# Last stage of a graph and expert kernel: six of eight blocks of A times rows by one Strassen level in 64-column stationaries

**Trace summary.** How to read it: one execution, slowest core, us unless ns; L and a number is a source line. 1 busy time by engine, 2 the same in 40 slices (tenths; PEclk the granted TensorE clock), 3 DMA queues, 4 the chain that set the end, 5 groups by cost and what they waited for, 6 DMA issues and landing times.

```text
span 1013.0 us, 12547 instructions
## 1 busy us (share of the span) xinstructions
PE 988.2 (98%) x3610; PEld 532.2 (53%) x3618; DVE 345.9 (34%) x1322; ACT 310.1 (31%) x601; POOL 178.6 (18%) x216
## 2 busy tenths in 40 slices
PE   8999999999999999999998999979999999999997
PEld 5555555555555444444443688624555454555554
DVE  6323223323323344334434586571121111211114
ACT  4644645645541000000001254232313223132231
POOL 4110010010010122121222165541010110100101
PEclk9999999999999999999999999999999999999999
DMA  9995675366104798888876278279879797797650
GB/s 365 423 413 195 260 318 240 133 291 271 62 0 167 304 338 306 307 308 303 327 278 262 81 241 271 79 211 392 301 286 355 277 367 276 271 372 269 259 167 21
DMA packets 64466, 262.54 MB, mean 259 GB/s; under 512 B 8836, under 2 KB 24904, under 8 KB 52102
## 3 DMA queue, kind: packets, MB, share of 16 engines
q1 hardware_dynamic: 61254, 257.16, 67.1%
q0 software_dynamic: 2864, 4.39, 1.3%
q10 hardware_dynamic: 272, 0.13, 0.0%
HBM read 243.85 MB, written 20.01 MB: 260 GB/s over the span
## 4 chain that ended last, share of the span: by engine, by line
PE 91%; DVE 3%; ACT 2%; issue 2%; DVEq 1%; DMA 1%; POOL 1%; another core or an unknown queue 1%; ACTq 0%; POOLq 0%; SPq 0%
PE PA L1611 22%; PE PA L1631 22%; PE PA L1860 21%; PE O L1806 3%; PE O L1923 3%; PE O L1680 3%; PE T L1943 2%; PE SR L1923 1%; PE O L1652 1%; PE SM L1923 1%; PE PA L1589 1%; PE O L1642 1%; PE O L1901 1%; ACT U L727 1%; PE T L1932 1%
## 5 line engine op out<-in xcount | busy, mean ns | idle before, releaser
L1860 PE MATMUL PA<-ring,S 128*128 128x512 f32 x512 | 235.0, 599 | 4.6 <-issue 3.5
L1631 PE MATMUL PA<-ring,S 128*128 128x512 f32 x512 | 229.8, 595 | 0.9 <-DVE S L968 0.5
L1611 PE MATMUL PA<-ring,U 128*128 128x512 f32 x512 | 226.7, 595 | 0.1
L1611 PEld LDWEIGHTS PA<-ring,U 128*128 128x128 f32 x512 | 94.8, 190 | 106.6 <-issue 106.5
L1631 PEld LDWEIGHTS PA<-ring,S 128*128 128x128 f32 x512 | 95.4, 190 | 101.8 <-issue 98.7
L1860 PEld LDWEIGHTS PA<-ring,S 128*128 128x128 f32 x512 | 92.5, 191 | 104.3 <-issue 100.1
L647 ACT ACTIVATE work<-ring 128x2048 int8<-128x2048 f32 x64 | 122.3, 1910 | 9.2 <-issue 4.9
L904 POOL DMA_INDIRECT y_d<-R,work x40 | 45.3, 1132 | 50.0 <-DVE R L1386 40.5
L795 ACT ACTIVATE work<-T,work 128x64 f32<-128x64 f32 x112 | 29.1, 311 | 64.6 <-PE T L1932 52.1
L892 POOL DMA_INDIRECT disp_d<-work x32 | 31.9, 998 | 96.2 <-DVE work L1308 88.9
L937 POOL DMA_DIRECT2D out_x<-work x7 | 5.9, 837 | 232.7 <-DVE work L1559 232.7
(11 more groups left out here) (262 smaller groups left out, 1053.6 us busy)
## 6 DMA issues: line engine op xcount, KB each, us to landing
ring<-in_adj_cols SPq DMA_DIRECT2D x52, 2048.0 KB, 8.8
ring<-in_adjT_cols SPq DMA_DIRECT2D x32, 2048.0 KB, 9.0
ring<-w_d SPq DMA_DIRECT2D x128, 256.0 KB, 3.7
ring<-in_adj_cols SPq DMA_DIRECT2D x8, 1024.0 KB, 12.6
ring<-in_Wr SPq DMA_DIRECT2D x4, 2048.0 KB, 9.4
w_d<-ring SPq DMA_DIRECT2D x8, 1024.0 KB
work<-in_w SPq DMA_DIRECT2D x16, 256.0 KB
disp_d<-U SPq DMA_DIRECT2D x4, 650.0 KB, 19.5
```

The source lines that it names most:

```text
L1611: mm = nc.tensor.matmul(out_T[:, :], X[:, t * D:(t + 1) * D], ring[slot][t // HT][:, (t % HT) * BW:(t % HT + 1) * BW], start=n == 0, stop= ...
L1631: mm = nc.tensor.matmul(PA[k % 2][:, :], S[:, t * D:(t + 1) * D], ring[slot][t // HT][:, (t % HT) * BW:(t % HT + 1) * BW], start=t == 0, s ...
L1860: mm = nc.tensor.matmul(PA[slot][:, :], S[:, t * D:(t + 1) * D], ring[1][t // HT][:, (t % HT) * BW:(t % HT + 1) * BW], start=t == 0, stop= ...
```

**Timings so far.**

| what | value |
|---|---|
| time, median of 3 | 1009.59 us (1009.29 to 1010.35) |
| the profiled execution | 1014.73 us, span 1013.0 us |
| TensorE busy | 988.2 us (98%) |
| VectorE busy | 345.9 us (34%) |
| ScalarE busy | 310.1 us (31%) |
| GpSimd busy | 178.6 us (18%) |
| mean granted TensorE clock | 0.995 |
| products of the last stage (L1860), busy | 235.0 us, from 667 to 988 us of the span |
| VectorE in 740 to 780 us of the span | 5.83 of 40 us |
| DMA engines in 740 to 780 us | 84% busy, 310 GB/s |

**Task.**

```python
# 1: x = x + L0_gnn(layernorm(x), adj)          two graph layers, two products with adj
# 2: x = x + L0_ffn(layernorm(x))               top-1 of 8 experts with capacity
x = x + L1_gnn(layernorm(x), adj)
x = x + L1_ffn(layernorm(x))

def L1_gnn(input, A):
    return A @ (input * W)                       # 4096x4096 times 4096x128

def L1_ffn(x):
    h = relu(x @ Wi.T + bi)                      # 128 -> 256
    for l in range(2):
        shared = h @ Ws[l].T + bs[l]
        routed = h @ Wr[l, e].T + br[l, e]       # e = route_id of the row's segment of 64
        h = relu(shared + routed + h)
    return h @ Wo.T + bo                         # 256 -> 128
```

**Modification.** Blocks 1 to 6 are computed by one level of Strassen's scheme (in the form with seven products). The rows S are cut by tiles in pairs and by their 128 columns in halves of 64 (B11 to B22); the adj block by the same pairs of tiles and by its 512 columns in halves of 256. Each product has a stationary of 128 x 64 and a moving operand of 128 x 256. Two of them, to the lower and upper 64 partitions of a bank, are issued one after the other as a pair. There are 14 pairs per quarter, 56 per block, in place of 32 matmuls. VectorE makes the sums of the parts of the moving operand, four forms of 128 x 1024 per quarter (three into buffers, one in place in the ring), with two buffers for those in turn; the sums of parts of S are made once (row_forms). At the end of a block the partial sums that are shared are copied, added and brought in by two matmuls of 128 x 128 times 128 x 256 (select). Block 0 and block 7 stay as they were. The output product of block k-1 moves behind the start of the next block, into bank SR instead of T[0], and its addition on VectorE with it. The refills of the ring wait for the split block's quarters, and the first refill comes ahead of the first expert weights. The places of the pieces between the products are new (split_block and TAIL3).

```diff
+        HC = D // 2
+        NQ = NT // 2
+        QP = NQ // 4
+        SW = BW // 2
+        tf = [ring[0][0][:, NQ * HC * i:NQ * HC * (i + 1)] for i in range(4)]
+        T1, T2, T3, T4n = [v.rearrange("p (q c) -> p q c", q=NQ, c=HC) for v in tf]
+        def form_buffer(v):
+            return v.rearrange("p (q c) -> p q c", q=QP, c=SW)
+        at = 4 * NQ * HC
+        S1 = [form_buffer(ring[0][0][:, at + QP * SW * i:at + QP * SW * (i + 1)]) for i in range(2)]
+        at += 2 * QP * SW
+        S2 = [form_buffer(ring[0][0][:, at + QP * SW * i:at + QP * SW * (i + 1)]) for i in range(2)]
+        at = KH * BW + 2 * BW
+        S4 = [form_buffer(U[:, at + QP * SW * i:at + QP * SW * (i + 1)]) for i in range(2)]
+        Eh = W[:, 0:SW]
+        Fh = W[:, SW:2 * SW]
+        sel_all = W[:, 2 * SW:2 * SW + P]
+        sel_low = W[:, 2 * SW + P:2 * SW + 2 * P]
+        def parts(qq):
+            v = ring[1][qq // 2][:, qq % 2 * QUART:(qq % 2 + 1) * QUART].rearrange("p (q j i c) -> p q j i c", q=QP, j=2, i=2, c=SW)
+            return v[:, :, 0, 0, :], v[:, :, 1, 0, :], v[:, :, 0, 1, :], v[:, :, 1, 1, :]
+        rows_of = S.rearrange("p (q j d c) -> p q j d c", q=NQ, j=2, d=2, c=HC)
+        B11, B12, B21, B22 = rows_of[:, :, 0, 0, :], rows_of[:, :, 0, 1, :], rows_of[:, :, 1, 0, :], rows_of[:, :, 1, 1, :]
+        SPLIT = range(1, NB - 1)
+        def quarters_done(b, qq):
+            return 3 + (b - 1) * 4 + qq + 1
...
+            refill3(1, 0)
             for g in range(NG):
                 load_group(1, g)
-            for q in range(4):
+            for q in range(1, 4):
                 refill3(1, q)
-            for b in range(2, NB + 1):
-                if b < NB:
-                    refill3(b, 0)
+            for b in range(2, NB):
+                refill3(b, 0)
+                refill3(b, 1)
                 load_group(b, 0)
-                if b < NB:
-                    refill3(b, 1)
                 load_group(b, 1)
+                refill3(b, 2)
                 load_group(b, 2)
-                if b < NB:
-                    refill3(b, 2)
                 load_group(b, 3)
-                if b < NB:
-                    refill3(b, 3)
+                refill3(b, 3)
+            for g in range(NG):
+                load_group(NB, g)
...
-                nc.scalar.activation(oT, PA[1 - slot][:, :], ACT.Copy, scale=w_g[:, 0:1]).then_inc(s_oT, 1)
+                nc.scalar.activation(oT, PA[1][:, :], ACT.Copy, scale=w_g[:, 0:1]).then_inc(s_oT, 1)
...
+                    if n == SB and k in SPLIT:
+                        act.wait_ge(s_cross, k)
+                        nc.scalar.copy(Eh, PA[0][:, 0:SW]).then_inc(s_e, 1)
...
+                dve.wait_ge(s_wkept, 16 * NS)
+                alone(dve)
+                dve.wait_ge(s_hid2, len(CHUNKS) - FIRST)
+                alone(dve)
+                nc.vector.tensor_tensor(T1, B12, B11, ALU.subtract)
+                nc.vector.tensor_tensor(T3, B22, B12, ALU.subtract)
+                dve.drain()
+                nc.vector.tensor_tensor(T2, B22, T1, ALU.subtract)
+                dve.drain()
+                nc.vector.tensor_tensor(T4n, B21, T2, ALU.subtract).then_inc(s_tform, 1)
+            def sum_forms(b, qq):
+                c = (b - 1) * 4 + qq
+                q11, q12, q21, q22 = parts(qq)
+                dve.wait_ge(s_ring[1][qq], b * 16 + 128)
+                alone(dve)
+                if c >= 2:
+                    dve.wait_ge(s_quart3, 3 + c - 1)
+                    alone(dve)
+                nc.vector.tensor_tensor(S1[c % 2], q21, q22, ALU.add).then_inc(s_form, 1)
+            def cross_forms(b, qq):
+                q11, q12, q21, q22 = parts(qq)
+                nc.vector.tensor_tensor(q21, q11, q21, ALU.subtract).then_inc(s_form, 1)
+                dve.drain()
+            def second_forms(b, qq):
+                c = (b - 1) * 4 + qq
+                q11, q12, q21, q22 = parts(qq)
+                nc.vector.tensor_tensor(S2[c % 2], S1[c % 2], q11, ALU.subtract).then_inc(s_form, 1)
+                dve.drain()
+            def third_forms(b, qq):
+                c = (b - 1) * 4 + qq
+                q11, q12, q21, q22 = parts(qq)
+                nc.vector.tensor_tensor(S4[c % 2], q12, S2[c % 2], ALU.subtract).then_inc(s_form, 1)
+            def add_cross(b):
+                dve.wait_ge(s_e, b)
+                alone(dve)
+                nc.vector.tensor_tensor(Fh, PA[0][:, SW:BW], Eh, ALU.add).then_inc(s_f, 1)
+                dve.drain()
+            def add_outer(b):
+                dve.wait_ge(s_quart3, quarters_done(b, 3))
+                alone(dve)
+                nc.vector.tensor_tensor(Eh[HC:P, :], PA[1][HC:P, SW:BW], Eh[HC:P, :], ALU.add).then_inc(s_ef, 1)
...
+                nc.vector.tensor_tensor(ob, SR[:, :], x3, ALU.add).then_inc(s_out, 1)
...
+            def split_step(k):
+                if k > 1:
+                    add_outer(k - 1)
+                sum_forms(k, 1)
+                cross_forms(k, 1)
+                second_forms(k, 1)
+                third_forms(k, 1)
+                if k > 1:
+                    out_rows3(k - 1)
+                aggregate_rows(k)
+                sum_forms(k, 2)
+                normed(k)
+                cross_forms(k, 2)
+                second_forms(k, 2)
+                third_forms(k, 2)
+                sum_forms(k, 3)
+                cross_forms(k, 3)
+                raw_rows(k, 0)
+                raw_rows(k, 1)
+                second_forms(k, 3)
+                third_forms(k, 3)
+                if k + 1 in SPLIT:
+                    sum_forms(k + 1, 0)
+                    cross_forms(k + 1, 0)
+                raw_rows(k, 2)
+                raw_rows(k, 3)
+                if k + 1 in SPLIT:
+                    second_forms(k + 1, 0)
+                add_cross(k)
+                if k + 1 in SPLIT:
+                    third_forms(k + 1, 0)
+            row_forms()
+            sum_forms(1, 0)
+            cross_forms(1, 0)
+            second_forms(1, 0)
+            third_forms(1, 0)
+            for k in SPLIT:
+                split_step(k)
+            add_outer(NB - 2)
+            out_rows3(NB - 2)
+            aggregate_rows(NB - 1)
...
+            def pair(bank, cols, low, low_in, high, high_in, start=False):
+                nc.tensor.matmul(bank[0:HC, cols], low, low_in, start=start, stop=False, skip_group_check=True)
+                return nc.tensor.matmul(bank[HC:P, cols], high, high_in, start=start, stop=False, skip_group_check=True)
+            def first_pairs(k, qq, lo=0, hi=QP):
+                c = (k - 1) * 4 + qq
+                q11 = parts(qq)[0]
+                pe.wait_ge(s_form, 4 * c + 3)
+                for q in range(lo, hi):
+                    pair(PA[0], slice(0, SW), B11[:, qq * QP + q, :], q11[:, q, :], T2[:, qq * QP + q, :], S2[c % 2][:, q, :],
+                         start=qq == 0 and q == 0)
+            def cross_pairs(k, qq):
+                c = (k - 1) * 4 + qq
+                s3 = parts(qq)[2]
+                pe.wait_ge(s_form, 4 * c + 2)
+                for q in range(0, QP, 2):
+                    mm = pair(PA[0], slice(SW, BW), T3[:, qq * QP + q, :], s3[:, q, :], T3[:, qq * QP + q + 1, :], s3[:, q + 1, :])
+                if qq == 3:
+                    mm.then_inc(s_cross, 1)
+            def right_pairs(k, qq, lo=0, hi=QP):
+                c = (k - 1) * 4 + qq
+                q22 = parts(qq)[3]
+                if qq == 0:
+                    pe.wait_ge(s_oT, k + 2)
+                pe.wait_ge(s_form, 4 * c + 1)
+                for q in range(lo, hi):
+                    pair(PA[1], slice(SW, BW), T4n[:, qq * QP + q, :], q22[:, q, :], T1[:, qq * QP + q, :], S1[c % 2][:, q, :],
+                         start=qq == 0 and q == 0)
+            def left_pairs(k, qq, lo=0, hi=QP):
+                c = (k - 1) * 4 + qq
+                q12 = parts(qq)[1]
+                pe.wait_ge(s_form, 4 * c + 4)
+                for q in range(lo, hi):
+                    mm = pair(PA[1], slice(0, SW), B21[:, qq * QP + q, :], q12[:, q, :], B22[:, qq * QP + q, :], S4[c % 2][:, q, :])
+                if hi == QP:
+                    mm.then_inc(s_quart3, 1)
+            def select(b):
+                pe.wait_ge(s_ef, b)
+                nc.tensor.matmul(PA[1][:, SW:BW], sel_all, Fh, start=False, stop=True, skip_group_check=True)
+                nc.tensor.matmul(PA[1][:, 0:SW], sel_low, Eh, start=False, stop=True, skip_group_check=True).then_inc(s_agg3, 1)
...
-                pe.wait_ge(s_out, k)
...
                     pe.wait_ge(s_h0, k)
+                    pe.wait_ge(s_out, k)
...
-                        mm = nc.tensor.matmul(T[t // 2 if k == NB else 0][:, t * D:(t + 1) * D], h_a[:, kk * BW + t * P:kk * BW + (t + 1) * P],
+                        mm = nc.tensor.matmul((T[t // 2] if k == NB else SR)[:, t * D:(t + 1) * D], h_a[:, kk * BW + t * P:kk * BW + (t + 1) * P],
...
```

(126 more changed lines are left out.)

**Predicted.** The prediction took TensorE to bound the last stage. Its terms, -9 (pairs) + 1 (breaks) + 3 (waits for rows) + 1 (start) = -4 us, gave 1005.6 us, 8 in 10 between 999.5 and 1013.

**Effect.** The kernel now needs 1.2% more time.

The changed kernel takes 1022.08 us (median of 4, 1021.34 to 1023.27) against 1009.88 us; the ratio is 1.0122 with a 95% interval of 1.0109 to 1.0134. It is slower by 12.2 us; the forecast was 1005.6 us.

The account below looks back on a forecast made before the run.

Parts of the forecast that it names:

- 9 us gained by the pairs: In six split blocks, 56 pairs and two select matmuls replace 32 full matmuls: 1.5 us less per block, 9 us in all.
- breaks between them (1 us): Pieces between the pairs cut the pairing more often than before: perhaps 0.2 us per block, 1 us in all.
- waits for the normalised rows (3 us): TensorE waits for the normalised rows behind 5.4 us of pairs, before 6.0 us of matmuls: some 0.5 us per block.
- at the start (1 us): The first split block waits some 1 us for VectorE's row forms.
- The price of a pair: Two half-width matmuls side by side on TensorE: 0.45 us, read from the routed groups, barely more than half a full matmul.
- one form in the gap on VectorE to be free: In the chain to the normalised rows, VectorE hides one form in its 1.8 us wait for the power.
- That VectorE would stay below TensorE: The forms add 16 operations per block, up to 22 us of VectorE in some 40, still below TensorE.
- The rival named in the forecast: Serial VectorE delivers forms or routed-product copies late: 1.5 us more per block, 1014 us; a slower kernel had chance 0.18.

**Why the forecast of a gain was wrong.**

The forecast was 1005.6 us: 9 us gained by the pairs, given back in part by breaks between them (1 us), by waits for the normalised rows (3 us) and at the start (1 us). Measured were 1022.1 us, 12.2 us slower than before.

**The main cause of the slower time is the start of the first split block.** The forecast gave it 1 us, for VectorE's forms of the rows. It cost 8 us, by another thing: the second quarter of adj for that block was asked for behind 16 expert weights, which held the DMA queue for 17.3 us. VectorE, which now must form a quarter before TensorE can use it, waited 6.6 us for it, and TensorE 2.1 us for the form and 4.2 us for the normalised rows that came behind it on VectorE. Behind each of the two waits the granted clock was down, at half of full speed for the pairs (steps of 0.43 in place of 0.216 us between 704.3 and 707.2 us and again from 714.3), which is the level of 1.2 GHz; eleven such steps and the first layer at 2.67 in place of 1.91 us are 3.1 us. With the first loads in the order of the later blocks, and nothing else changed, the kernel took 1014.0 us: 8.1 us of the 12.2. The granted clock was then 1.00 from 700 us on, and of the two waits 1.5 us for the normalised rows were left, so 2.1 us and 2.7 us of waits and the 3.1 us at the lower clock make up nearly all of the gain. The step that failed is that the forecast looked at what VectorE had to do at the start and not at when its input came, although a new reader with an earlier deadline had been put between the DMA and TensorE.

**The price of a pair was a little too high, the breaks were far too cheap.** The forecast took 0.45 us per pair from the routed products, 56 pairs for 25.2 us, and 0.2 us per block for breaks. The trace has 0.43 us per pair inside a run, 24.1 us per block, so both halves of the array do work at once; with the two selects that is 25.0 us where 32 whole matmuls take 27.6. But each change from pairs to whole stationaries and back cost about 0.3 us, and a split block has nine such stretches of whole stationaries where the old one had two (around its routed products). The 0.45 us already held part of such a break: eight routed pairs took 3.60 us between whole matmuls and take 3.45 us between pairs. A forecast that prices a matmul by its mean can't see the number of breaks; with three stretches fewer in each block, and all instructions the same, a steady block fell from 41.75 to 40.79 us, 0.32 us per stretch, and the kernel took 1017.0 us. The weight load of the first whole matmul starts together with it behind a pair, and 0.42 us ahead of it behind a whole one. The Trainium skill, TensorEngine Tiling (Array Packing), Key Properties, says that a change of the tiling mode, and not of the tile alone, drains TensorE; by that rule a kernel pays per change of mode and not per matmul. The trace of the changed kernel and the run with fewer stretches agree, at 0.3 us per stretch.

**The wait for the normalised rows came, larger, and not for the reason in the forecast.** It foresaw 0.5 us per block, because less work of TensorE lies between the sum's transposes and those of the normalised rows, and it took the chain between them to end just when TensorE asked for it. It read that from a row of the weight load, which had idled 0.24 us; the matmuls had not waited, and the rows had been ready 0.66 us ahead of them. It also held one form in the gap on VectorE to be free. The wait was 0.75 us, and that form was its cause: GpSimd's operation between the statistics and the power took 1.07 instead of 0.23 us while VectorE added two SBUF operands. With that form moved behind the normalised rows GpSimd took 0.23 us, the waits in the blocks 2 to 6 were gone, the steady block was 40.92 us, and the kernel took 1017.1 us. So the shorter room made no wait by itself: the chain ended 0.1 us ahead of TensorE. It did leave no room for the form, for moving the transposes one run of two pairs later, with the form in its place, gave the same 40.92 us and 1016.5 us. The Trainium skill, SBUF — State Buffer, Who interferes with whom, says that a VectorE instruction with two SBUF inputs contends with a GpSimd instruction that reads SBUF, that the ports which the two share are an exclusive lock, and that the order of issue decides which of them is blocked. The trace agrees: VectorE's form began at 794.47, GpSimd's operation at 794.72 us, and both ended within 0.1 us of each other.

**That VectorE would stay below TensorE was right.** It was busy 25.8 of 40 us in the steady stretch, 64% (forecast about 70%), a form took 1.22 us, and apart from the chain above TensorE waited for no form there. The rival named in the forecast, a VectorE that delivers late in every block, did not make the loss.

Together, with the loads in order, the transposes of the rows later and three stretches less, the kernel took 1004.4 us, 5.3 us faster than before, in steady blocks of 39.97 against 41.52 us. So with six stretches in a block and no wait the scheme gains 1.5 us per block. As it was placed, the seven stretches more than before (some 2.1 us) and the wait (0.75 us) ate the whole 2.6 us that the pairs save in a steady block and left it 0.2 us longer, where the forecast had it 0.8 us shorter; the late quarter added the 8.1 us.

What stays open: with the loads in order the kernel was 4.3 us slower than before, while its last stage is only 2.9 us longer in the traces. The profiled execution of the kernel before was 4.9 us longer than its timed ones; its last stage began at 667.0 us, and in the six other traces at 661.2 to 664.2 us, so most of the 4.9 us seem to lie ahead of the stage, and the rest may lie in it. Of the 2.9 us some 1.4 are six blocks at 0.23 us; the rest is not taken apart here.

**What to carry to other kernels.**

When an engine is put between the loads and TensorE, its deadline for each load is the one that counts: go through the DMA queue in issue order at the first block too, where one-off loads stand ahead. Products with half-width stationaries were worth their arithmetic here only in long runs; count the changes to whole ones in the schedule and price each (0.3 us here), and put pieces with whole stationaries next to each other. A gap in a chain that GpSimd fills was not free for a VectorE operation with two SBUF operands (0.8 us here). Before a chain is called late, see in the trace whether the matmul waited or only its weight load.

**What the runs showed of the hardware.**

- Two stationaries of 64 columns, issued in turn, run fully side by side: 0.43 us per pair with 256 moving float32 columns each, half of a whole matmul of 512 columns (0.86 us), and the records of the two start within 0.04 us, mostly within 0.01.
- A stretch of whole stationaries between pairs costs 0.3 us more than its own matmuls: 0.1 us ahead of it, 0.15 us in it, 0.05 us behind it (read from four transposes; 0.32 us each when three stretches less were run).
- VectorE and GpSimd held each other up both ways: GpSimd's 0.23 us became 1.07, and its addition of 128 x 512 took 2.09 instead of 1.27 us beside VectorE's forms, while the form of the same moment took 2.12 in place of 1.22 us (timelines of POOL and DVE, changed kernel):

```profile
798.46 2.09 POOL L977 TENSOR_TENSOR work<-work 128x512 f32<-128x512 f32 x1 [1.44 <-DVE work L1645]
...
799.51 2.12 DVE L1612 TENSOR_TENSOR ring<-ring 128x1024 f32<-128x1024 f32 x1
```

- The granted clock fell behind waits of TensorE of 2.1 and 4.2 us (to 0.75 and 0.73 in the 5 us windows there), in a stage where it is otherwise busy throughout, and gave 3.1 us of the loss. With the loads in order one wait of 1.5 us was left at that place, and the clock stayed at 1.00.
